# Arccos attention with experts: 512 of 16384 columns of three ScalarE passes done on GpSimd

**Profiler page.** One profiled execution on the slowest core, in us unless ns is written; L12 is line 12 of the kernel. 1 busy time (PEld: TensorE's weight loads), 2 busy tenths in 40 slices (PEclk: granted clock), 3 DMA queues, 4 the chain that ended last, 5 costly groups with the idle time before them and its releaser, 6 DMA issues.

```text
span 5139.0 us, 37936 instructions
## 1 busy us (share of the span) xinstructions
PE 3060.0 (60%) x10488; PEld 820.4 (16%) x10622; DVE 4018.2 (78%) x4298; ACT 4788.6 (93%) x1261; POOL 1943.9 (38%) x678
## 2 busy tenths in 40 slices
PE   5445555555555544564457655665666566565799
PEld 3001111111111000010011111111111111111344
DVE  5778888888888877787688777877877787778577
ACT  4999999999999999999999999999999999999521
POOL 3344435543454334433443344334433443344000
PEclk8766777777777677657767678786867867686799
DMA  3000010000000000000011101010100101010200
GB/s 93 6 6 22 20 29 27 29 20 26 23 29 22 29 9 11 10 10 2 12 30 33 31 25 37 18 41 7 53 11 27 35 27 37 8 48 2 83 33 13
DMA packets 98897, 132.57 MB, mean 26 GB/s; under 512 B 37095, under 2 KB 74614, under 8 KB 98743
## 3 DMA queue, kind: packets, MB, share of 16 engines
q1 hardware_dynamic: 97167, 127.55, 8.0%
q0 software_dynamic: 576, 2.10, 0.1%
q10 hardware_dynamic: 1000, 1.31, 0.1%
HBM read 98.82 MB, written 31.98 MB: 25 GB/s over the span
## 4 chain that ended last, share of the span: by engine, by line
ACT 59%; issue 19%; DVE 11%; PE 8%; DMA 0%; DVEq 0%; ACTq 0%; SPq 0%
ACT X L1554 15%; ACT X L1527 12%; ACT X L1538 11%; ACT X L1546 10%; ACT X L1574 6%; PE psum L1794 3%; DVE X L1212 3%; DVE ncol L1222 3%; ACT X L1570 2%; DVE X L1198 2%; ACT L1538 1%; PE psum L1043 1%; PE psum L1017 1%; PE psum L1126 1%; PE psum L1058 1%
## 5 line engine op out<-in xcount | busy, mean ns | idle before, releaser
L1480 POOL TENSOR_TENSOR X<-X 128x2048 f32<-128x2048 f32 x504 | 1798.1, 3601 | 2082.7 <-DVE X L1198 2082.7
L1017 PE MATMUL psum<-stacks 128*128 128x512 bf16 x3962 | 1616.9, 500 | 990.1 <-DVE X L1212 464.0
L1212 DVE TENSOR_TENSOR X<-psum,X 128x1024 f32<-128x1024 f32 x1024 | 1189.0, 1220 | 467.3 <-ACT X L1538 444.0
L1198 DVE TENSOR_SCALAR X<-psum 128x1024 f32<-128x1024 f32 x1024 | 1196.9, 1219 | 133.8 <-PE psum L1017 102.8
L1043 PE MATMUL psum<-X,vp 128*32 128x512 f32 x4096 | 674.6, 822 | 978.7 <-DVE vp L1235 978.7
L1222 DVE TENSOR_REDUCE ncol<-X 128x4 f32<-128x8192 f32 x111 | 963.7, 8682 | 229.8 <-ACT X L1574 207.3
L1546 ACT ACTIVATE X<-X 128x4096 f32<-128x4096 f32 (+1 forms) x192 | 898.0, 4740 | 9.6 <-DVE X L1212 9.5
L1538 ACT ACTIVATE X<-X 128x4096 f32<-128x4096 f32 x256 | 904.8, 3605 | 0.7
L1554 ACT ACTIVATE X<-X,consts 128x16384 f32<-128x16384 f32 x64 | 892.9, 13951 | 0.8
L1527 ACT ACTIVATE X<-X,consts 128x8192 f32<-128x8192 f32 x126 | 889.7, 7108 | 0.0
L1574 ACT ACTIVATE X<-X 128x8192 f32<-128x8192 f32 x111 | 775.1, 7024 | 2.0
(11 more groups left out here) (207 smaller groups left out, 1470.2 us busy)
## 6 DMA issues: line engine op xcount, KB each, us to landing
V<-expert_w SPq DMA_DIRECT2D x64, 512.0 KB, 3.6
stacks<-qk_parts SPq DMA_DIRECT2D x256, 64.0 KB
stacks<-qk_parts SPq DMA_DIRECT2D x62, 192.0 KB
head_out<-evac SPq DMA_DIRECT2D x32, 256.0 KB, 2.0
qk_parts<-V SPq DMA_DIRECT2D x192, 32.0 KB, 1.5
qk_parts<-X SPq DMA_DIRECT2D x42, 128.0 KB, 2.0
expert_w<-u_t SPq DMA_DIRECT2D x17, 256.0 KB, 2.6
rows<-in_L_ffn_Wr_dram SPq DMA_DIRECT2D x16, 256.0 KB, 2.8
```

What stands on the lines that cost most here:

```text
L1017: return nc.tensor.matmul(dst, stacks[:, 1, buf, keys:keys + P], stacks[:, 0, buf, q0:q0 + n], start=True, stop=True)
L1198: nc.vector.tensor_scalar(X[:, m % 2, i, j * CW:(j + 1) * CW], ps_cos[j % 2], -CLIP, CLIP, ALU.max, ALU.min).then_inc(cos_ok, 1)
L1212: nc.vector.tensor_tensor(part, ps_cos[j % 2], part, ALU.mult).then_inc(cos_ok, 1)
L1480: nc.gpsimd.tensor_tensor(own, own, own, ALU.mult).then_inc(square_ok, 1)
```

**Old kernel.**

- time, median of 3 (lowest to highest): 5145.64 us (5142.68 to 5153.93)
- profiled execution, its own time: 5140.75 us, span 5139.0 us
- ScalarE (ACT) busy: 4788.6 us (93%)
- VectorE (DVE) busy: 4018.2 us (78%)
- TensorE (PE) busy: 3060.0 us (60%)
- GpSimd (POOL) busy: 1943.9 us (38%)
- L1480, GpSimd's squares: 504 of 3601 ns, 1798.1 us
- L1554, ScalarE's second logarithm: 64 of 13951 ns, 892.9 us

**Task.**

```python
q = _l2norm(to_heads(q))
k = _l2norm(to_heads(k))
cos = jnp.einsum('bhsd,bhtd->bhst', q, k)
g_dist = jnp.arccos(jnp.clip(cos, -1.0 + EPS, 1.0 - EPS)) * SPHERE_RADIUS
attn_score = (1.0 + g_dist / BANDWIDTH ** 0.5) ** (-D_INTRINSIC - ALPHA)   # power -3.2
n_r = jnp.sum(attn_score, axis=-1)
n_c = jnp.sum(attn_score, axis=-2)
k_tilde = (n_r ** (-A))[..., :, None] * attn_score * (n_c ** (-A))[..., None, :]
probs = k_tilde / jnp.maximum(jnp.sum(k_tilde, axis=-1, keepdims=True), 1e-12)
out = jnp.einsum('bhst,bhtd->bhsd', probs, v)
```

**Modification.** For 62 of the 64 blocks (all but the first and the last), ScalarE's arctangent, second logarithm and exponential leave out the first 512 columns of tile 0. GpSimd evaluates the same function of the product there: a polynomial with 14 coefficients in pairs, then its square. That is 21 instructions of 128 x 512: 14 with two tensors (the square of the argument, six products, six sums, the final square) and 7 of multiply-and-add with constants. The two constants of the next pair are applied between the product and the sum of the present one, in a buffer of two. Beside a block with token work, the split of the token stands after the first three pairs. VectorE's column sum waits for the result. ScalarE's first logarithm is cut into 5 and 3 tiles in place of 4 and 4.

```diff
+    WIDTH = 512
+    HALF_POWER = (0.22074544, 0.2747732, 0.27789333, 0.16783102, 0.04685655,
...
+    PAIRS = len(HALF_POWER) // 2 - 1
+    POWER_STEPS = 2 + 3 * PAIRS
...
-        LOG_PIECES = ((0, 4), (4, 8))
+        LOG_PIECES = ((0, 5), (5, 8))
...
+        def powered(k, m):
+
+            return not (isinstance(k, int) and 4 * k + m in (0, NB - 1))
+
+        def rest_of(k, m, a, b):
+
+            skip = WIDTH if a == 0 and powered(k, m) else 0
+            return X[:, m % 2, a:b, :].rearrange("p t s -> p (t s)")[:, skip:]
...
+                        if a == 0 and powered(k, m):
+                            hold(dve, power_ok, n)
                         nc.vector.reduce_sum(ncol[:, a:b], X[:, m % 2, a:b, :], AX.X).then_inc(sums_ok, 1)
...
+                def power_term(k, m, j):
+
+                    nc.gpsimd.tensor_scalar(pair[:, j % 2, :], X[:, m % 2, 0, 0:WIDTH], HALF_POWER[2 * j + 1],
+                                            HALF_POWER[2 * j], ALU.mult, ALU.add).then_inc(series_ok, 1)
+
+                def power_start(k, m):
+
+                    n = 4 * k + m
+                    own = X[:, m % 2, 0, 0:WIDTH]
+                    hold(pool, cos_ok, mults(n, 0) - PER + 1)
+                    nc.gpsimd.tensor_tensor(square_t[:, :], own, own, ALU.mult).then_inc(series_ok, 1)
+                    nc.gpsimd.tensor_scalar(series[:, :], own, HALF_POWER[-1], HALF_POWER[-2], ALU.mult, ALU.add
+                                            ).then_inc(series_ok, 1)
+                    power_term(k, m, PAIRS - 1)
+
+                def power_pair(k, m, j):
+
+                    before = (4 * k + m - 1) * POWER_STEPS + 3 + 3 * (PAIRS - 1 - j)
+                    hold(pool, series_ok, before)
+                    nc.gpsimd.tensor_tensor(series[:, :], series[:, :], square_t[:, :], ALU.mult).then_inc(series_ok, 1)
+                    if j:
+                        power_term(k, m, j - 1)
+                    hold(pool, series_ok, before + 1)
+                    nc.gpsimd.tensor_tensor(series[:, :], series[:, :], pair[:, j % 2, :], ALU.add).then_inc(series_ok, 1)
+
+                def power_end(k, m):
+
+                    n = 4 * k + m
+                    hold(pool, series_ok, n * POWER_STEPS)
+                    nc.gpsimd.tensor_tensor(X[:, m % 2, 0, 0:WIDTH], series[:, :], series[:, :], ALU.mult
+                                            ).then_inc(power_ok, 1)
...
                 def emit(k, m, beside):
+                    raised = has(k, m + 1) and powered(k, m + 1)
+                    if raised:
+                        power_start(k, m + 1)
+                        for j in range(PAIRS - 1, PAIRS // 2 - 1, -1):
+                            power_pair(k, m + 1, j)
                     if beside == "weights" and old_token(k, m):
                         token_parts(expert(k, m))
+                    if raised:
+                        for j in range(PAIRS // 2 - 1, -1, -1):
+                            power_pair(k, m + 1, j)
+                        power_end(k, m + 1)
                     if has(k, m + 2):
                         for i in range(BT):
                             square(k, m + 2, i)
...
-                    own = tiles(m, 0, BT)
+                    own = rest_of(k, m, 0, BT)
                     nc.scalar.activation(own, own, ACT.Ln, bias=theta_c, scale=-2.0).then_inc(log2_ok, 1)
```

More of the change, by code:

```diff
@@ L39, in pre_ln_arccos_attention_moe_kernel @@
     TINY = 1e-12
+    WIDTH = 512
+    HALF_POWER = (0.22074544, 0.2747732, 0.27789333, 0.16783102, 0.04685655,
+                  -0.00211988, 0.0055489684, 0.011366735, 0.00030105538, -0.0049138735,
+                  0.000107382955, 0.00195573, 1.1141572e-05, -0.00035675603)
+    PAIRS = len(HALF_POWER) // 2 - 1
+    POWER_STEPS = 2 + 3 * PAIRS
     x_rows = x.rearrange("b s d -> (b s) d")
@@ L87, in pre_ln_arccos_attention_moe_kernel @@
         small2 = sb("small2", [P, 256], fp32)
+        series = sb("series", [P, WIDTH], fp32)
+        square_t = sb("square_t", [P, WIDTH], fp32)
+        pair = sb("pair", [P, 2, WIDTH], fp32)
         ident = sb("ident", [P, P], fp32)
@@ L626, in pre_ln_arccos_attention_moe_kernel @@
         log2_ok = sem("log2_ok")
+        series_ok = sem("series_ok")
+        power_ok = sem("power_ok")
         score_ok = sem("score_ok")
@@ L1544, in angles @@
                         act.wait_ge(cos_ok, mults(n, b - 1))
-                        own = tiles(m, a, b)
+                        own = rest_of(k, m, a, b)
                         nc.scalar.activation(own, own, ACT.Arctan).then_inc(atan_ok, 1)
```

**After the run.** Run time went up by 0.55%.

The changed kernel takes 5173.03 us (median of 5 runs, 5171.56 to 5174.48) where the kernel before took 5143.25 us (median of 5): ratio 1.0055, 95% interval 1.004 to 1.0069. It is slower by 30 us.

The account below looks back on a forecast made before the run. The prediction took ScalarE to bound the kernel outside the token stretch and GpSimd to become the limit in 16 token blocks: 5145.6 - 60 + 70 = 5156 us, range 5122 to 5190 us.

Parts of the forecast that it names:

- second half of the polynomial: In 16 token blocks, between split and squares on GpSimd: seven two-input steps, two one-input steps and waits, estimated at 10.4 us.
- The loss itself: Whole kernel: 60 us gained against 70 us lost, 5156 us from 5145.6 us; slower by over 0.2% given chance 0.45.
- The token interval: In 16 token blocks, one logarithm's end to the next: 33.6 + 10.4 + 28.5 + 5.3 = 77.8 us, GpSimd the limit.
- to the split, after the norms: Token blocks: from ScalarE's logarithm end at 663.61 to GpSimd's split at 693.18, which waits for VectorE's norms; 29.6 us.
- eight squares: Token blocks: GpSimd's squares after the polynomial's second half, taken as 28.5 us.
- last logarithm, its wait included: Token blocks: ScalarE's last logarithm, of three tiles, 3/8 of 14.12, put at 5.3 us.
- two-input steps: GpSimd's polynomial: seven such steps in the second half, put at 1.16 us each, with waits of about 0.18 us.
- one-input steps: GpSimd's polynomial: two such steps in the second half, put at the cast's 0.61 us.
- The loss of 70 us: In 16 token blocks GpSimd becomes the limit: 77.8 us in place of 73.4 us, 16 x 4.4 = 70 us lost.
- The 73.4 us taken for before: Token blocks of the kernel before: one logarithm's end to the next, (1648.14 - 547.46) / 15 = 73.4 us.
- The gain of 60 us in the 46 other blocks: Blocks without token work: three ScalarE passes shortened by 512 columns save about 1.3 us a block, 46 x 1.3 = 60 us.
- GpSimd has the room there: Blocks without token work: GpSimd idles 45 us; twenty-one steps, some 21 to 25 us, end about when the first clip does.

**Why the forecast of a small loss was right, and three of its terms were not.**

The main cause of the measured outcome is the place of the token's split. In 16 of the 62 changed blocks GpSimd did the split in the middle of the polynomial, the split had to wait for VectorE's norms, and so the second half of the polynomial, 10.94 us, fell between split and squares, on a chain that ScalarE's first logarithm waits for. With nothing changed but the split put behind the whole polynomial, the kernel took 5102.2 us in place of 5173.0 us; with the split put ahead of it, 5386.2 us. An interval runs from the start of one second logarithm to the start of the next; the 16 with token work took 74.4 us with the split behind the polynomial, 79.1 us in the middle and 92.1 us ahead of it.

- **Direction and mechanism: right.** The prediction named this chain and these 16 blocks, put a loss there against a gain in the other 46, and gave 5156 us with a range of 5122 to 5190 us; it came out at 5173.0 us, 17 us above. The loss itself, put at 10 us, was 30 us: it is the difference of two larger terms, and both were off. GpSimd bounds the token blocks: ScalarE waited 120.2 us for its squares, in 32 waits, two in each of the 16 blocks; before, it waited for none.
- **The token interval, put at 77.8 us: too small.** It took 79.0 to 79.1 us. The terms, in one block:

| from one logarithm's end to the next | forecast | measured |
|---|---|---|
| to the split, after the norms | 29.6 us | 30.06 us (671.34 to 701.40) |
| split | 4.0 us | 4.04 us |
| second half of the polynomial | 10.4 us | 10.94 us |
| eight squares | 28.5 us | 28.5 us |
| last logarithm, its wait included | 5.3 us | 5.5 us |

The second half was mis-sized because its two-input steps were read off the split's subtraction, 1.16 us, which has one bf16 operand. Six of the seven have two different fp32 operands and take 1.28 us, 0.72 us more. The seventh, a square, takes 1.04 us. The groups of GpSimd in the changed kernel (busy us, mean ns | idle before):

```profile
L1524 POOL TENSOR_TENSOR series<-series,square_t 128x512 f32<-128x512 f32 x372 | 476.3, 1280 | 64.9 <-POOL series L1528 53.2 <-POOL pair L1507 11.7
L1528 POOL TENSOR_TENSOR series<-series,pair 128x512 f32<-128x512 f32 x372 | 476.1, 1280 | 30.9 <-POOL series L1524 11.1
L1507 POOL TENSOR_SCALAR pair<-X 128x512 f32<-128x512 f32 x372 | 233.6, 628 | 31.0
L1534 POOL TENSOR_TENSOR X<-series 128x512 f32<-128x512 f32 x62 | 65.7, 1059 | 11.1 <-POOL series L1528 11.1
...
L1544 POOL TENSOR_TENSOR V<-V 128x512 f32<-128x512 f32 x16 | 18.6, 1160 | 2.9 <-POOL V L1542 2.9
```

The one-input steps, put at the cast's 0.61 us, took 0.63 us. The half microsecond more before the split is VectorE's products: 18.83 us, where TensorE's mean granted clock was 0.56 of full speed, in place of 18.32 us at 0.97 in the block that the forecast was read from.

- **The loss of 70 us: 92.5 us.** 16 x (79.11 - 73.33). The 73.4 us taken for before was right.
- **The gain of 60 us in the 46 other blocks: 52.7 us.** In 41 of the 47 intervals without token work ScalarE saved 1.26 to 1.29 us, as forecast. The first and the last, which hold passes of an unchanged block, saved 0.42 and 0.85 us. In the interval ahead of the token blocks the gain turned into 1.34 us of loss, since ScalarE there waited 2.5 us for VectorE's products; in three later ones it waited 0.3 to 1.4 us for them, and they gained 0.88 us or lost 0.13 and 0.27 us. The stretches outside the intervals were 7.6 us shorter, so the gain comes to 60.3 us in all, but by luck: in the kernel before with only the logarithm cut into 5 and 3 these stretches were 6.1 us shorter too, without any polynomial.
- **"GpSimd has the room there", in the blocks without token work: right.** In one such block the polynomial ran from 2641.47 to 2665.81 us, 24.3 us, the squares followed at once, 2.6 us after the start of the first clip (2.4 us before the change), and ScalarE waited for no square in any of these blocks.
- **Not seen: VectorE, with TensorE behind it, is the next limit of the token blocks.** With the split behind the polynomial the intervals were still 3.0 us above ScalarE's 71.4 us, and in the whole run ScalarE waited 53.2 us for VectorE's products. 1.4 us of the 3.0 went away when GpSimd left the polynomial out there, so that nothing computed those columns (5083.2 us). The overlap with GpSimd had lengthened VectorE's norms, from 6.1 to 8.95 us in one block; that the norms alone make the 1.4 us is not shown. The other 1.65 us stayed: ScalarE still waited 32.9 us for the products, and the products 58.8 us for TensorE's second cosines. Nothing further was taken apart.
- **The cut of the first logarithm into 5 and 3 tiles** cost nothing alone (5147.5 us against 5149.3 us, ratio 1.0001) and saved 30 us with the polynomial (5203.3 us with 4 and 4).

**What to carry to other kernels.**

When work is moved to an engine with idle time, ask not how much idle time it has but what stands behind the new work in its queue: an engine that takes its queue in order, as GpSimd did here, and waits in the middle of the new work for another engine spends its idle time there, and the rest of the new work lands on the path (10.94 us in each of 16 blocks). Put work that is ready ahead of work that must wait. And the blocks that carry extra work have their own limit: take the gain block by block, not as an average, and price the engine that comes next.

**What the runs showed of the hardware.**

- A GpSimd instruction over 128 x 512 costs by its operands: 1.04 us for a tensor times itself, 1.16 us for fp32 with bf16, 1.28 us for two different fp32 tensors, 0.63 us for a tensor with two constants. The Trainium skill, "GPSIMD Engine Reference", section "Elementwise — side-by-side cycle accounting", puts a two-input instruction at about 2.6 cycles an element, which with that page's clock of 1.2 GHz is an estimate of 2.6 x 512 / 1.2 GHz = 1.11 us without dispatch; the 1.04 to 1.28 us measured here lie on both sides of it, and the one-input step takes half.
- While GpSimd worked, some small VectorE instructions with operands in SBUF took longer, by up to about one of GpSimd's instructions. Beside the whole polynomial, in steps of up to 1.28 us, some of those of the norms went from 0.18 to as much as 1.28 us. In the changed kernel the 64-column product for the values (L1258) took 1.78 us at 736.07, while GpSimd squared in instructions of 3.6 us, and 0.23 us at 746.96, when it had ended. The long ones did not change from the kernel before: the column sums 8679 ns against 8682 ns, the products with one operand in PSUM 1218 ns against 1220 ns. The Trainium skill, "SBUF — State Buffer", section "Who interferes with whom", says that a VectorE instruction with two SBUF inputs, or one in a two-port mode, shares a port pair with GpSimd and that the loser waits for the whole instruction, while reductions never contend; the trace agrees: the longest of those named, 1.28 us and 1.78 us, stay within one GpSimd instruction of 1.28 us and 3.6 us, and the column sums, which are reductions, did not change.
- VectorE's products followed TensorE's granted clock, not GpSimd. In the changed kernel, beside the polynomial, the sixteen products of one block took 18.83 us at a mean granted clock of 0.56 of full speed, and those of the next 18.37 us at 0.91. In the kernel before, with GpSimd idle, two blocks took 18.83 us at 0.55 and 18.38 us at 0.91. The clock's two levels are 1.2 and 2.4 GHz, and each of these figures is a mean over both. TensorE's idling ahead does not tell the two blocks of the changed kernel apart: after its sums it idled 4.55 us ahead of the slower one and 4.38 us ahead of the faster.
